# Token attention: maxima 18 slots ahead of the scores, projections in later slots, and DVE's order within a slot

## The chip, the cores and the metric

The kernel runs on one core of a Trainium2 chip. The metric is the device time of one execution in microseconds. Before the change, three runs gave 3392.06, 3395.21 and 3401.18 us; the median is 3395.21.

## What is computed

The reference takes an image batch of 2 x 128 channels x 48 x 48. A first block is a convolution with neighbourhood attention; then the 2304 positions of each image become tokens, and the token block follows: layer norm, attention with 8 heads, and a mixture of 8 experts. The change lies in the token attention alone:

```python
q = shape(hidden_states @ wq)
k = shape(hidden_states @ wk)
v = shape(hidden_states @ wv)
scores = jnp.einsum('bhqd,bhkd->bhqk', q, k)
scores = scores + compute_bias(rel_bias, S, S)
attn = jax.nn.softmax(scores.astype(jnp.float32), axis=-1).astype(scores.dtype)
out = jnp.einsum('bhqk,bhkd->bhqd', attn, v)
out = out.transpose(0, 2, 1, 3).reshape(B, S, N_HEADS * D_KV)
return out @ wo
```

The bias depends on the distance of two tokens alone, and is constant beyond a short reach on either side. Softmax needs the maximum of each query's scores before the exponentials.

## The kernel before

**Tiles.** A head of one image is a step: 2 images x 8 heads are the heads 0 to 15, called `n` where their scores are worked on and `m` (the next one) where they are prepared. The 2304 tokens are 18 tiles of 128 (`KT`) or 6 chunks of 384 queries (`BANDS`, `BAND`). A step is a list of 54 slots (`SLOTS`): 6 chunks times 9 pairs of key tiles (`PAIRS`). Slot `g` belongs to chunk `g // 9`.

**What a slot does.** PE scores a pair of key tiles against the chunk's queries (L1269 with the high parts, L1272 with low parts and a row that holds the negative maximum), finds a *unit* of maxima (`find_max`, L1260), and weighs the values of the pair two slots back (`weigh`, L1283, the lag is `LAG`). DVE adds the near bias to score tiles close to the diagonal (`add_near`, L1420) and reads the unit: near bias for some units (L1447), then a reduction (L1451). ACT takes the exponentials (L1383). A unit is one query tile against six key tiles; a head has 54 of them, 9 for each chunk, and they need one pair of PSUM banks, so a unit waits for the reduction of the one before.

**Maxima on their way.** When the 9 units of a chunk are read, DVE joins them (`join_max`, L1458 and L1462), and SP stores the column in memory, waits for it, and loads it back as a row into the query tile, twice (`max_rows`, L1189 and L1194). PE's first score of the chunk waits for the row (`row_in`).

**The shared bank.** The PSUM bank `a_x` serves the 12 projections of a head (`project`, L1253; ACT takes the high part, L1366 or L1369; DVE the rest, `split_proj`, L1474 for keys and L1476 for queries) and the 6 output products (`output`, L1291), one for each chunk, three slots behind the chunk's end. DVE divides the output by the row sum (`divide`, L1484 and L1488) and POOL adds it to the tokens. PE's next user of the bank waits for the split or the divide of the one before (`take`, L1302).

**What sets the order.** Each engine runs its own list; the tables say which slot does what. `PROJ` is the order of the projections as (1 for keys or 0 for queries, chunk), `PROJ_SLOT` their slots in the step before, `FIRST_MAX` the number of slots at a step's start that still find maxima of the step's own head, `QK_SLOT` the slot in which the next head's projection weights are split. `unit_at` (L1152) and `join_at` (L1158) turn a slot into a unit and a join. With `FIRST_MAX = 4`, units of the next head run from slot 4 on, 50 slots ahead of its scores.

**The steps.** `run` (L1103) begins with an opening step without scores, which prepares head 0. Then come head 0, loops over pairs of heads (three passes for image 0, two for image 1, with two heads between), and the last heads written out. Head 15 has no next head to prepare.

Of the kernel before, what the change touches and what calls it, by code (L numbers as in the profile page):

```python
# [26 lines left out]
BANDS = SIDE // BROWS  # L27
# [952 lines left out]
PAIRS = KT // 2  # L980
SLOTS = BANDS * PAIRS
UNITS = SLOTS
GROUPS = KT // (2 * CT)
LAG, P_RING = 2, 3

PROJ = [(1, 0), (1, 1), (0, 0), (1, 2), (1, 3), (0, 1), (1, 4), (1, 5), (0, 2), (0, 3), (0, 4), (0, 5)]
PROJ_SLOT = [0, 1, 2, 4, 5, 6, 7, 8, 9, 10, 11, 13]
FIRST_MAX = 4
QK_SLOT = 26
KEEP, OUT = 1, 3  # L990
ROWS = 16 * 2
ZC = P + 2
# [59 lines left out]
def attention_stage(env, x_hi, x_lo, tok, v_store, bias_store, max_store, w_head, w_o, w_f, loaded, expert_w):  # L1052
# [5 lines left out]
    with ExitStack() as ctx:  # L1058
# [98 lines left out]

        def join_at(n, m, a, g):  # L1158

            c, j = divmod(g, PAIRS)  # L1160
            if j != FIRST_MAX:
                return None
            if c == 0:
                return (n, a, BANDS - 1) if weighs(n) else None
            return (m, 1 - a, c - 1) if m is not None else None

        @block.sync
        def _(sp):
            def qk_load(m):
                if not isinstance(m, int) or m:  # L1170
                    sp.wait_ge(s["qk_lo"], 1 * m)
                sp.dma_start(qk_f[:, :], w_head[number(m) % H1]).then_inc(s["qk_in"], 16)

            def near_load(m, par):
                sp.dma_start(bias_m[par][:, :], bias_store[:, number(m) % H1, SUN:NB]).then_inc(bm_in[par], 16)

            def late_load(m, par):
                sp.dma_start(bias_s[par][:, :], bias_store[:, number(m) % H1, 0:SUN]).then_inc(bs_in[par], 16)
                sp.dma_start(vh[par][:, :, 0:D1], v_store[number(m) // H1, :, number(m) % H1]).then_inc(v_in[par], 16)

            def out_load(m, par):
                sp.dma_start(wo_f[par][:, :], w_o[number(m) % H1]).then_inc(wo_in[par], 16)

            def max_rows(m, par, c):

                sp.wait_ge(s["max_col"], BANDS * m + c + 1)
                if c or not isinstance(m, int) or m:
                    sp.wait_ge(s["row_in"], ROWS * BANDS * m + ROWS * c)
                sp.dma_start(max_store[c % 2].rearrange("k p -> p k"), m_neg[:, c % 2, :],  # L1189
                             allow_slow_non_contiguous=True).then_inc(s["turned"], 16)  # L1190
                sp.wait_ge(s["turned"], 16 * BANDS * m + 16 * (c + 1))
                row = max_store[c % 2].rearrange("k p -> (k p)").unsqueeze(0)
                for to in (D1, HALF + D1):
                    sp.dma_start(q_lm[par][to:to + 1, chunk(c)].bitcast(F32), row).then_inc(s["row_in"], 16)  # L1194

            def step(n, m, m_next, a):
                b = 1 - a
                if n is None:
                    qk_load(0)
                    near_load(0, 0)  # L1200
                    late_load(0, 0)
                    out_load(0, 0)
                    qk_load(1)
                    near_load(1, 1)
                    for to, w, done in zip(w_f, expert_w, loaded):
                        sp.dma_start(to[:, :, :], w).then_inc(done, 16)
                else:
                    if m is not None:
                        if left_over(n):
                            sp.wait_ge(s["weighted"], SLOTS * n)  # L1210
                        late_load(m, b)
                    if weighs(n):
                        max_rows(n, a, BANDS - 1)
                    if m is not None:
                        if left_over(n):
                            sp.wait_ge(s["z"], BANDS * n)
                        out_load(m, b)
                    if m_next is not None:
                        qk_load(m_next)
                        sp.wait_ge(s["max_read"], UNITS * n + UNITS)  # L1220
                        near_load(m_next, a)
                if m is not None:
                    for c in range(BANDS - 1):
                        max_rows(m, b, c)

            run(sp, step)
# [20 lines left out]
        def _(pe):  # L1247
# [46 lines left out]
            def step(n, m, m_next, a):  # L1294
                b = 1 - a

                free = []
                if left_over(n):
                    if weighs(n) and not (isinstance(n, int) and n == N - 1) or isinstance(n, int):
                        free.append((s["out"], BANDS * n - 1))  # L1300

                def take(evacuated):  # L1302

                    while free:
                        pe.wait_ge(*free.pop())
                    free.append(evacuated)

                if n is None:
                    pe.wait_ge(s["ready"], READY)
                for g in slots(n):  # L1310
                    c, j = divmod(g, PAIRS)
                    if j == OUT and has_before(n, c):
                        pn, pc = chunk_before(n, c)
                        take((s["out"], BANDS * pn + pc + 1))
                        if pc == 0:
                            pe.wait_ge(wo_in[a if c else b], 16 * (half(pn) + 1))
                        output(pn, a if c else b, pc)
                    if m is not None and g in PROJ_SLOT:
                        i = PROJ_SLOT.index(g)
                        if i == 0:  # L1320
                            pe.wait_ge(s["qk_lo"], 1 * m + 1)
                        take((s["proj_lo"], 2 * BANDS * m + i + 1))
                        project(m, b, i)
                    if weighs(n):
                        if g == 0:
                            pe.wait_ge(s["proj_lo"], 2 * BANDS * n + 2 * BANDS)
                        if j == 0:
                            pe.wait_ge(s["row_in"], ROWS * BANDS * n + ROWS * (c + 1))
                        score(n, a, g)
                    unit = unit_at(n, m, a, g)  # L1330
                    if unit is not None:
                        of, buf, u = unit
                        need = projected_for(u)
                        if of is m and (u == 0 or need > max(projected_for(v) for v in range(u))):
                            pe.wait_ge(s["proj_hi"], 2 * BANDS * m + need)
                        if u or left_over(of):
                            pe.wait_ge(s["max_read"], UNITS * of + u)
                        find_max(of, buf, u)
                    if g >= LAG and weighs(n):
                        if g == LAG:  # L1340
                            pe.wait_ge(v_in[a], 16 * (half(n) + 1))
                        weigh(n, a, g - LAG)
                    elif g < LAG and left_over(n):
                        weigh(n - 1, b, SLOTS - LAG + g)
# [4 lines left out]
        def _(act):  # L1349
# [38 lines left out]
            def step(n, m, m_next, a):  # L1388
                b = 1 - a
                if n is None:  # L1390
                    split_qk(m)
                for g in slots(n):
                    c, j = divmod(g, PAIRS)
                    if m is not None and g in PROJ_SLOT:
                        project(m, b, PROJ_SLOT.index(g))
                    if weighs(n):
                        if g == 0:
                            act.wait_ge(bs_in[a], 16 * (half(n) + 1))
                        exponentials(n, a, g)
                    if j == KEEP and has_before(n, c):  # L1400
                        keep_out(*chunk_before(n, c))
                    if m_next is not None and g == QK_SLOT:
                        split_qk(m_next)

            run(act, step)

# [1 line left out]
        def _(dve):  # L1408
# [86 lines left out]
            def step(n, m, m_next, a):  # L1495
# [2 lines left out]
                    split_qk(m)  # L1498
                for g in slots(n):
                    c, j = divmod(g, PAIRS)  # L1500
                    if weighs(n):
                        if g == 0:
                            dve.wait_ge(bs_in[a], 16 * (half(n) + 1))
                        add_near(n, a, g)
                    if m is not None and g in PROJ_SLOT:
                        split_proj(m, b, PROJ_SLOT.index(g))
                    unit = unit_at(n, m, a, g)
                    if unit is not None:
                        of, buf, u = unit
# [3 lines left out]
                    join = join_at(n, m, a, g)  # L1513
                    if join is not None:
                        join_max(*join)
                    if j == OUT and has_before(n, c):
                        divide(*chunk_before(n, c))
                    if m_next is not None and g == QK_SLOT:
                        split_qk(m_next)

            run(dve, step)

# [384 lines left out]
```

## Time and profile before

| | us |
|---|---|
| median of three runs | 3395.21 |
| the profiled execution | 3398.66 |
| its span on the core | 3396.8 |
| PE busy in the span | 2994.9 (88%) |
| DVE busy | 2016.4 (59%) |
| ACT busy | 1527.3 (45%) |
| POOL busy | 278.6 (8%) |
| first projection to first score | 772.65 to 882.86 |
| first score of head 0 to first score of head 15 | 882.86 to 2688.95 |

The opening step and the heads make up some 2000 us of the span; the convolution block lies ahead of them and the experts behind. Busy shares are means over stretches with different limits: what counts is, slot by slot, which wait of PE ends last. In a row of the order of time the columns are start, duration, engine, line, operation, output and inputs, shape and count, and, where the engine was idle just before, for how long and who ended it.

### The profile page before, as it was taken

What the parts mean: (1) busy time and instruction counts of PE and PEld (TensorE: products, weight loads), DVE (VectorE), ACT (ScalarE), POOL (GpSimd) and SP (SyncE); (2) the same over time, 40 slices, a digit from 0 to 9 for tenths busy, and PEclk for the clock granted to TensorE, in tenths of its full rate; (3) what the DMA queues carried; (4) which work ended last, traced back from release to release, by engine and by line L of the source; (5) the groups of instructions that cost most, each with busy time, mean ns of one, the idle gap of its engine ahead of it and who ended that gap; (6) DMA issues with size and microseconds to landing.
All of it is one profiled execution on the core that took longest, in us unless ns stands there. A gap on an engine that the chain in (4) does not pass through costs nothing. (4 is left out here: it accounts for less than half of the span.)

```text
span 3396.8 us, 53130 instructions
## 1 busy us (share of the span) xinstructions
PE 2994.9 (88%) x16684; PEld 1914.9 (56%) x16684; DVE 2016.4 (59%) x3853; ACT 1527.3 (45%) x2421; POOL 278.6 (8%) x332
## 2 busy tenths in 40 slices
PE   6578949874799999999999999989999996999999
PEld 5577838752344444444444444444444446988888
DVE  3422423235666666666666666666666517777777
ACT  2233234240344444444444545444444454555555
POOL 0000000130000000000000000000000001111111
PEclk9855965785799999999999999999999995999999
DMA  1360153042000000000000000000000000000000
GB/s 73 72 80 7 37 87 53 8 122 86 12 8 5 12 9 5 12 13 1 12 12 8 5 12 12 1 13 12 8 5 9 1 0 1 6 5 5 5 2 7
DMA packets 112845, 71.70 MB, mean 21 GB/s; under 512 B 80128, under 2 KB 106560, under 8 KB 111848
## 3 DMA queue, kind: packets, MB, share of 16 engines
q1 hardware_dynamic: 110056, 59.14, 7.7%
q0 software_dynamic: 2304, 9.44, 2.1%
q8 instruction: 126, 2.06, 0.4%
q14 instruction: 71, 0.58, 0.1%
q10 hardware_dynamic: 288, 0.48, 0.0%
HBM read 47.67 MB, written 21.36 MB: 20 GB/s over the span
## 5 line engine op out<-in xcount | busy, mean ns | idle before, releaser
L1383 ACT ACTIVATE a_p<-a_s,a_bias_s 128x768 f32<-128x768 f32 (+1 forms) x912 | 786.1, 867 | 796.5 <-PE a_s L1272 493.7
L1451 DVE TENSOR_REDUCE a_tm<-a_m 128x6 f32<-128x768 f32 x864 | 825.7, 956 | 186.6 <-PE a_m L1260 172.9
L1283 PE MATMUL a_o<-a_p,a_v 128*64 128x384 f32 x3456 | 752.6, 514 | 1.0 <-ACT a_of L1360 0.3
L1269 PE MATMUL a_s<-a_q_hh,a_k_hl 128*128 128x384 f32 x1728 | 515.8, 380 | 0.0
L1269 PEld LDWEIGHTS a_s<-a_q_hh,a_k_hl 128*128 128x128 f32 x1728 | 272.2, 190 | 352.9 <-issue 278.1
L1272 PE MATMUL a_s<-a_q_lm,a_k_hl 64*128 64x384 f32 x1728 | 384.9, 442 | 0.0
L1260 PE MATMUL a_m<-a_k_hl,a_q_hh 64*128 64x384 f32 x1728 | 327.1, 375 | 52.4 <-DVE a_tm L1451 52.4
L1272 PEld LDWEIGHTS a_s<-a_q_lm,a_k_hl 64*128 64x128 f32 x1728 | 161.8, 184 | 217.8 <-issue 217.8
L1283 PEld LDWEIGHTS a_o<-a_p,a_v 128*64 128x64 f32 x3456 | 171.7, 135 | 199.5 <-issue 197.1
L1420 DVE SCALAR_TENSOR_TENSOR a_s<-a_bias_s,a_s 128x155 f32<-128x155 f32 (+2 forms) x448 | 144.6, 362 | 207.5 <-PE a_s L1272 206.3
L1241 POOL TENSOR_TENSOR tok<-tok,a_ho 128x384 f32<-128x384 f32 x96 | 96.6, 1006 | 1925.8 <-DVE a_ho L1488 1925.8
L1755 DVE SCALAR_TENSOR_TENSOR e_wf<-e_g_ps,e_b,e_wf 128x384 f32<-128x384 f32 x288 | 177.9, 618 | 112.4 <-ACT e_wf L1715 86.9
L1715 ACT ACTIVATE e_wf<-e_h_ps 128x384 f32<-128x384 f32 x288 | 141.8, 492 | 224.5 <-PE e_h_ps L1677 224.5
L519 PE MATMUL n_sc<-n_q,n_k 104*128 104x60 f32 (+3 forms) x768 | 155.2, 378 | 90.6 <-DMA n_k<-qk_store 87.7
L1447 DVE TENSOR_TENSOR a_m<-a_m,a_bias_m 128x128 f32<-128x128 f32 (+2 forms) x640 | 129.2, 242 | 174.0 <-PE a_m L1260 173.5
L1260 PEld LDWEIGHTS a_m<-a_k_hl,a_q_hh 64*128 64x128 f32 x1728 | 169.6, 193 | 91.5 <-DVE a_tm L1451 68.5
L1761 DVE TENSOR_TENSOR e_alo<-e_wf,e_ahi 128x384 fp32r<-128x384 f32 x288 | 213.3, 741 | 0.0
L519 PEld LDWEIGHTS n_sc<-n_q,n_k 104*128 104x128 f32 x768 | 155.0, 305 | 95.4 <-DMA n_k<-qk_store 89.2
L1253 PE MATMUL a_x<-x_hi,a_qkhi 128*128 128x384 f32 x192 | 89.3, 465 | 93.7 <-DVE a_ho L1488 36.6
L1253 PEld LDWEIGHTS a_x<-x_hi,a_qkhi 128*128 128x128 f32 x192 | 37.6, 196 | 214.1 <-DVE a_k_hl L1474 79.7
L1722 ACT ACTIVATE e_ahi<-e_wf 128x384 fp32r<-128x384 f32 x288 | 148.7, 516 | 0.4 <-DVE e_wf L1755 0.4
L1366 ACT ACTIVATE a_k_hl<-a_x,cst 128x384 fp32r<-128x384 f32 x96 | 55.9, 582 | 191.0 <-PE a_x L1253 190.1
(231 smaller groups left out, 4242.5 us busy)
## 6 DMA issues: line engine op xcount, KB each, us to landing
n_q<-qk_store POOLq DMA_DIRECT2D x48, 192.0 KB, 13.3
n_k<-qk_store SPq DMA_DIRECT2D x48, 192.0 KB, 13.3
v_store<-v_sb SPq DMA_DIRECT2D x6, 1152.0 KB, 5.1
a_v<-v_store SPq DMA_DIRECT2D x16, 432.0 KB, 3.7
e_wf<-w SPq DMA_DIRECT2D x3, 1536.0 KB, 9.7
a_q_lm<-max_store SPq DMA_DIRECT2D x192, 1.5 KB
t<-x SPq DMA_DIRECT2D x2, 1152.0 KB, 8.0
qk_store<-c_k_hi SPq DMA_DIRECT2D x12, 192.0 KB, 1.9
```

Of the source, the lines that this page charges most:

```text
L519: mm = pe.matmul(dst, k_aug[:, s, tile * TILE:(tile + 1) * TILE], q[:, r:r + nr, col:col + ncol], start=True, stop=True)
L1260: mm = pe.matmul(m_ps[:, k, 0:BAND], q_hh[b][rows(k), tile(qt)], every_other(k_hl[b], k, group), start=True, stop=True)
L1269: pe.matmul(s_ps[:, at + k, 0:BAND], k_hl[a][:, tile(2 * j + k)], q_hh[a][:, chunk(c)], start=True, stop=False)
L1272: mm = pe.matmul(s_ps[:, at + k, 0:BAND], k_hl[a][rows(k), tile(2 * j + k)], q_lm[a][rows(k), chunk(c)], start=False, stop=True)
L1283: mm = pe.matmul(o_ps[k * HALF:(k + 1) * HALF, 0, 0:BAND], vh[a][:, 2 * j + k, :], probs[:, 2 * (g % P_RING) + k, :], start=(j == 0), stop ...
L1383: ins = act.activation(probs[:, 2 * (g % P_RING) + first:2 * (g % P_RING) + last, :], s_ps[:, 2 * (g % 2) + first:2 * (g % 2) + last, 0:BA ...
L1420: dve.scalar_tensor_tensor(sc, bias_s[a][:, u0:u0 + near[1] - near[0]], bias_s[a][:, side:side + 1], sc, ALU.subtract, ALU.add).then_inc(s ...
L1451: dve.tensor_reduce(to, m_ps[:, :, 0:BAND].rearrange("p b (t x) -> p b t x", x=TILE), AX.X, ALU.max).then_inc(s["max_read"], 1)
L1715: act.activation(silu[:, i % 2, :], h_ps[:, i % 2, 0:BAND], ACT.Silu).then_inc(s["silu"], 1)
L1722: act.activation(a_hi[:, i % A_RING, :], a_f[:, i % A_RING, :], ACT.Copy).then_inc(s["hi"], 1)
L1755: dve.scalar_tensor_tensor(a_f[:, i % A_RING, :], g_ps[:, i % 2, 0:BAND], b3_sb[:, i:i + 1], silu[:, i % 2, :], ALU.add, ALU.mult).then_in ...
L1761: dve.tensor_tensor(a_lo[:, i % A_RING, :], a_f[:, i % A_RING, :], a_hi[:, i % A_RING, :].bitcast(F32), ALU.subtract).then_inc(s["lo"], 1)
```

## The change

The tables move the projections from slots 0 to 13 to slots 27 to 52, two or more apart, with the keys of chunks 4 and 5 ahead of the queries of chunk 1. `FIRST_MAX` becomes 36: only units 0 to 17 of the next head run in its predecessor's step (slots 36 to 53), the other 36 in the head's own slots 0 to 35. A chunk's maxima are joined at the first slot of the chunk before it (chunk 0's at slot 45 of the step before). SP's list follows: it handles chunk 1's row first, then the loads for the next head, then the rows of chunks 2 to 5, the near bias and chunk 0 of the next head. The weights are split at slot 8 for the head that is projected in the same step. PE's first user of the shared bank in a step waits for the last split of the step before. In DVE's slot, divide and split now come ahead of the near additions.

```diff
-PROJ = [(1, 0), (1, 1), (0, 0), (1, 2), (1, 3), (0, 1), (1, 4), (1, 5), (0, 2), (0, 3), (0, 4), (0, 5)]
-PROJ_SLOT = [0, 1, 2, 4, 5, 6, 7, 8, 9, 10, 11, 13]
-FIRST_MAX = 4
-QK_SLOT = 26
+PROJ = [(1, 0), (1, 1), (0, 0), (1, 2), (1, 3), (1, 4), (1, 5), (0, 1), (0, 2), (0, 3), (0, 4), (0, 5)]
+PROJ_SLOT = [27, 29, 31, 33, 35, 37, 40, 42, 44, 46, 50, 52]
+FIRST_MAX = 4 * PAIRS
+QK_SLOT = 8
...
         def join_at(n, m, a, g):
 
-            c, j = divmod(g, PAIRS)
-            if j != FIRST_MAX:
+            if g % PAIRS:
                 return None
-            if c == 0:
-                return (n, a, BANDS - 1) if weighs(n) else None
-            return (m, 1 - a, c - 1) if m is not None else None
+            c = (g - FIRST_MAX) // PAIRS - 1
+            if c < 0:
+                return (n, a, BANDS + c) if weighs(n) else None
+            return (m, 1 - a, c) if m is not None else None
+
+        ROWS_OF_M = (SLOTS - FIRST_MAX) // PAIRS - 1
...
-                else:
+                elif weighs(n):
+                    max_rows(n, a, ROWS_OF_M)
                     if m is not None:
                         if left_over(n):
                             sp.wait_ge(s["weighted"], SLOTS * n)
                         late_load(m, b)
-                    if weighs(n):
-                        max_rows(n, a, BANDS - 1)
-                    if m is not None:
                         if left_over(n):
                             sp.wait_ge(s["z"], BANDS * n)
                         out_load(m, b)
                     if m_next is not None:
                         qk_load(m_next)
-                        sp.wait_ge(s["max_read"], UNITS * n + UNITS)
+                    for c in range(ROWS_OF_M + 1, BANDS):
+                        max_rows(n, a, c)
+                    if m_next is not None:
                         near_load(m_next, a)
                 if m is not None:
-                    for c in range(BANDS - 1):
+                    for c in range(ROWS_OF_M):
                         max_rows(m, b, c)
...
                 free = []
-                if left_over(n):
-                    if weighs(n) and not (isinstance(n, int) and n == N - 1) or isinstance(n, int):
-                        free.append((s["out"], BANDS * n - 1))
+                if weighs(n):
+                    free.append((s["proj_lo"], 2 * BANDS * n + 2 * BANDS))
+                elif left_over(n):
+                    free.append((s["out"], BANDS * n - 1))
...
                 for g in slots(n):
                     c, j = divmod(g, PAIRS)
+                    if j == OUT and has_before(n, c):
+                        divide(*chunk_before(n, c))
+                    if m is not None and g in PROJ_SLOT:
+                        split_proj(m, b, PROJ_SLOT.index(g))
                     if weighs(n):
                         if g == 0:
                             dve.wait_ge(bs_in[a], 16 * (half(n) + 1))
                         add_near(n, a, g)
-                    if m is not None and g in PROJ_SLOT:
-                        split_proj(m, b, PROJ_SLOT.index(g))
...
-                    if j == OUT and has_before(n, c):
-                        divide(*chunk_before(n, c))
-                    if m_next is not None and g == QK_SLOT:
-                        split_qk(m_next)
+                    if n is not None and m is not None and g == QK_SLOT:
+                        split_qk(m)
```

In the changed file the same lines stand two or three numbers later. **PE, end of the opening step.** The maxima (`a_m`), a projection (`a_x` from `x_hi` and the weights) and the first scores of head 0 (`a_s`), before:

```order
L1253 MATMUL a_x<-x_lo,a_qkhi 128x384
L1260 MATMUL a_m<-a_k_hl,a_q_hh 128x384 x82
L1253 MATMUL a_x<-x_hi,a_qkhi 128x384
L1253 MATMUL a_x<-x_hi,a_qklo 128x384
L1253 MATMUL a_x<-x_lo,a_qkhi 128x384
L1269 MATMUL a_s<-a_q_hh,a_k_hl 128x384 x2
```

and now:

```order
L1262 MATMUL a_m<-a_k_hl,a_q_hh 128x384 x4
L1255 MATMUL a_x<-x_hi,a_qkhi 128x384
L1255 MATMUL a_x<-x_hi,a_qklo 128x384
L1255 MATMUL a_x<-x_lo,a_qkhi 128x384
L1262 MATMUL a_m<-a_k_hl,a_q_hh 128x384 x4
L1271 MATMUL a_s<-a_q_hh,a_k_hl 128x384 x2
```

The 82 matmuls in a row (41 units) ahead of the first score have shrunk to 4 (2 units), and no projection of the next head stands directly ahead of it.

**PE, an output and the projection behind it.** Before, slots 3 and 4 of head 1 (`ISA` is a wait against a register's value):

```order
L1291 MATMUL a_x<-a_wof0,a_of 128x130 x3
L1267 ISA
L1269 MATMUL a_s<-a_q_hh1,a_k_hl1 128x384 x2
L1272 MATMUL a_s<-a_q_lm1,a_k_hl1 128x384 x2
L1337 ISA
L1260 MATMUL a_m<-a_k_hl1,a_q_hh1 128x384 x2
L1278 ISA
L1283 MATMUL a_o<-a_p,a_v1 64x384 x2
L1305 ISA
L1253 MATMUL a_x<-x_hi,a_qkhi 128x384
```

and now the same slots:

```order
L1293 MATMUL a_x<-a_wof0,a_of 128x130 x3
L1269 ISA
L1271 MATMUL a_s<-a_q_hh1,a_k_hl1 128x384 x2
L1274 MATMUL a_s<-a_q_lm1,a_k_hl1 128x384 x2
L1340 ISA
L1262 MATMUL a_m<-a_k_hl1,a_q_hh1 128x384 x2
L1280 ISA
L1285 MATMUL a_o<-a_p,a_v1 64x384 x2
L1269 ISA
L1271 MATMUL a_s<-a_q_hh1,a_k_hl1 128x384 x2
```

The projection behind the output, with its wait for the bank (L1305), has gone; the next slot's score follows.

**DVE, divide, split and near additions.** Before, slots 11 to 13 of head 0 (`a_s` near addition, `a_q_lm1` split, `a_tm` reduction of the maximum, `a_rec` and `a_ho` divide):

```order
L1420 SCALAR_TENSOR_TENSOR a_s<-a_bias_s0,a_s 128x283
L1420 SCALAR_TENSOR_TENSOR a_s<-a_bias_s0,a_s 128x155
L1476 TENSOR_TENSOR a_q_lm1<-a_x,a_q_hh1 128x384
L1451 TENSOR_REDUCE a_tm<-a_m 128x2x3
L1420 SCALAR_TENSOR_TENSOR a_s<-a_bias_s0,a_s 128x27
L1451 TENSOR_REDUCE a_tm<-a_m 128x2x3
L1484 RECIPROCAL a_rec<-a_x 128x3
L1488 TENSOR_TENSOR a_ho<-a_x,a_rec 128x384
```

and now slots 30 and 31 of head 0:

```order
L1487 RECIPROCAL a_rec<-a_x 128x3
L1491 TENSOR_TENSOR a_ho<-a_x,a_rec 128x384
L1454 TENSOR_REDUCE a_tm<-a_m 128x2x3
L1479 TENSOR_TENSOR a_q_lm1<-a_x,a_q_hh1 128x384
L1423 SCALAR_TENSOR_TENSOR a_s<-a_bias_s0,a_s 128x27
L1423 SCALAR_TENSOR_TENSOR a_s<-a_bias_s0,a_s 128x155
L1454 TENSOR_REDUCE a_tm<-a_m 128x2x3
```

The divide stands ahead of its slot's reduction, the split ahead of its slot's near additions.

## Rows read from the trace of the kernel before

**Rows 1.** Stretches: length, busy PE, PEld, DVE, ACT, POOL (counts), granted clock, DMA.

```profile
772.00:882.90 110.90, 50.85 (x140) 25.51 (x141) 64.03 (x114) 6.79 (x14) 0.00 (x0) 0.50 0.15 51
882.90:897.20 14.30, 11.82 (x39) 6.30 (x37) 7.69 (x19) 6.45 (x8) 0.00 (x0) 0.52 0.23 42
1003.50:2689.00 1685.50, 1609.24 (x8568) 766.00 (x8566) 1127.37 (x2310) 819.63 (x1063) 84.57 (x84) 0.99 0.05 9
```

**Rows 2.** Order of time, PE, end of the opening step: unit 18, first score.

```profile
822.13 0.69 PE L1260 MATMUL a_m<-a_k_hl,a_q_hh 64*128 64x384 f32 x2 [1.15 <-DVE a_tm L1451]
...
882.86 0.84 PE L1269 MATMUL a_s<-a_q_hh,a_k_hl 128*128 128x384 f32 x2
```

**Rows 3.** Waits of PE, 883 to 2689 us: total, times, longest.

```profile
PE a_x L1253 <- DVE a_ho L1488: 36.6, 29, 1.8
PE a_x L1253 <- DVE a_k_hl L1474: 16.1, 27, 1.4
PE a_x L1253 <- issue: 14.9, 3, 5.1
PE a_x L1291 <- DVE a_q_lm L1476: 8.6, 15, 0.7
```

**Rows 4.** Order of time, PE, head 8: outputs, projections, scores.

```profile
1860.90 0.94 PE L1291 MATMUL a_x<-a_wof,a_of 128*128 128x130 f32 x6
1861.59 0.59 PE L1269 MATMUL a_s<-a_q_hh,a_k_hl 128*128 128x384 f32 x2
...
1874.55 0.44 PE L1253 MATMUL a_x<-x_hi,a_qkhi 128*128 128x384 f32 x1
...
1876.96 0.44 PE L1253 MATMUL a_x<-x_hi,a_qkhi 128*128 128x384 f32 x1
...
1889.06 0.51 PE L1269 MATMUL a_s<-a_q_hh,a_k_hl 128*128 128x384 f32 x2
...
1964.95 0.61 PE L1269 MATMUL a_s<-a_q_hh,a_k_hl 128*128 128x384 f32 x2
...
1965.78 0.34 PE L1260 MATMUL a_m<-a_k_hl,a_q_hh 64*128 64x384 f32 x2
...
1968.72 0.62 PE L1269 MATMUL a_s<-a_q_hh,a_k_hl 128*128 128x384 f32 x2
```

**Rows 5.** Order of time, DVE and PE, head 8, slots 12 and 13.

```profile
1886.73 0.96 DVE L1451 TENSOR_REDUCE a_tm<-a_m 128x6 f32<-128x768 f32 x1
...
1887.61 0.17 DVE L1484 RECIPROCAL a_rec<-a_x 128x3 f32<-128x3 f32 x1
1887.81 0.56 DVE L1488 TENSOR_TENSOR a_ho<-a_x,a_rec 128x384 f32<-128x384 f32 x1
1888.42 0.44 PE L1253 MATMUL a_x<-x_hi,a_qkhi 128*128 128x384 f32 x1 [0.93 <-DVE a_ho L1488]
```

**Rows 6.** Order of time, PE, head 15: two scores without a unit between.

```profile
2778.64 0.62 PE L1269 MATMUL a_s<-a_q_hh,a_k_hl 128*128 128x384 f32 x2
...
2780.37 0.62 PE L1269 MATMUL a_s<-a_q_hh,a_k_hl 128*128 128x384 f32 x2
```

**Rows 7.** Order of time, PE, back edge of the first loop.

```profile
1247.57 0.68 PE L1253 MATMUL a_x<-x_hi,a_qkhi 128*128 128x384 f32 x1 [5.08 <-issue]
```

**Rows 8.** Groups by form, DVE, 1003.5 to 2689 us: busy, mean ns, idle before.

```profile
L1447 DVE TENSOR_TENSOR a_m<-a_m,a_bias_m 128x128 f32<-128x128 f32 x252 | 74.3, 295 | 113.9 <-PE a_m L1260 113.4
...
L1474 DVE TENSOR_TENSOR a_k_hl<-a_x,a_k_hl 64x256 fp32r<-64x256 f32 x84 | 35.4, 422 | 31.3 <-ACT a_k_hl L1366 30.3
...
L1474 DVE TENSOR_TENSOR a_k_hl<-a_x,a_k_hl 64x128 fp32r<-64x128 f32 x84 | 24.2, 288 | 15.7 <-ACT a_k_hl L1366 14.4
```

**Rows 9.** Waits of SP's queue, whole span: total, times, longest.

```profile
SPq L1194 <- DMA max_store<-a_mn: 776.7, 96, 9.3
...
SPq L1188 <- DMA a_q_lm<-max_store: 69.4, 29, 3.2
```

**Rows 10.** Line 1189, the stores of the maxima: time to landing.

```profile
DMA to landing us min/median/max: 7.8/8.3/9.8
```

More of the change, by code:

```diff
@@ L1515, in step @@
                         join_max(*join)
-                    if j == OUT and has_before(n, c):
-                        divide(*chunk_before(n, c))
-                    if m_next is not None and g == QK_SLOT:
-                        split_qk(m_next)
+                    if n is not None and m is not None and g == QK_SLOT:
+                        split_qk(m)
             run(dve, step)
```

## The prediction

> **What bounds the kernel now.** I read the stretches first, then the waits of PE, then the order of time in single slots. In the attention stage PE is the bound: over fourteen heads it is busy 1609.24 us of 1685.50 at a granted clock of 0.99, while DVE is busy 1127 and ACT 820 [rows 1]. The exception is the opening step, which has no scores: there PE is busy 50.85 us of 110.90 at clock 0.50 [rows 1], and before each maximum it waits over 1 us for DVE's reading of the one before [rows 2]. In the heads PE's waits are nearly all for one thing, the single bank a_x, which projections and output products share: 36.6 us for the divide, 16.1 for the split of keys, 8.6 for the split of queries, 61.3 together; beside them 14.9 us in three pieces that wait for nothing in the program [rows 3].
>
> **What a head would take without these waits.** Head 8 from its slot 13 to its slot 53 has no projection: 1968.72 - 1889.06 = 79.66 us for 40 slots and four outputs. An output adds 1861.59 - 1860.90 = 0.69 us, so a slot is (79.66 - 2.76) / 40 = 1.92 us, small waits for near tiles included; the barest is half of 1968.72 - 1964.95, 1.88 [rows 4]. A slot with a projection is 1876.96 - 1874.55 = 2.41 [rows 4], so a projection adds 0.52. A head of 54 slots, 6 outputs and 12 projections is then 103.7 + 4.1 + 6.2 = 114.1 us. Fifteen heads, from 882.86 [rows 2] to the end of the third stretch at 2689 [rows 1], take 1806.1, against 15 x 114.1 = 1711: 95 us are lost, of which 61.3 + 14.9 are idle [rows 3]; the rest is work at the low clock behind idle time (a projection matmul of 0.68 us instead of 0.44 [rows 4, 7]) and small waits.
>
> **Part 1, the opening.** It now holds 18 units of the maximum instead of 50. Unit 18 starts at 822.13, the first score at 882.86: 60.7 us hold 32 units and one projection [rows 2]. The removed units are bound by the chain from matmul to reduction and back, so all of it lies on PE's path. Against it, five projections instead of four stand ahead of the first unit, so one unit is no longer hidden in a projection's round trip: about 1.5 us. Saved: 59 (57 to 61). Chunk 0's row has nine units, over 15 us, to arrive; its trip is priced under the slower rival.
>
> **Part 2, the end.** Head 15 now has 36 units instead of 4. Its slots without one take 2780.37 - 2778.64 = 1.73 us [rows 6], with one 1.92: 32 x 0.19 = 6 us added (5 to 9).
>
> **Part 3, the projections and the divide.** With two slots or more between projections, a split is over before the next projection asks for the bank; the two that come right behind an output (slots 31 and 40) ask for it after a whole slot. Now DVE is late because of its order: in slot 12 of head 8 the reduction of the maximum (0.96) runs ahead of the reciprocal and the multiply, and PE's next projection stands idle 0.93 us [rows 5]. The two take 0.76 us together, from 1887.61 to the multiply's end, so with the divide first they fit in the whole slot, 1.9 us, that lies between. So I count the 61.3 us of bank waits as gone. Of the 95 us there remains:
> - The three idle pieces of 5 us at the loops' back edges stay: 14.9, and about 1 us each of low clock behind them, 18 in all [rows 3, 7].
> - Head 0 starts at clock 0.52 for 14.3 us [rows 1]; before, projections and waits filled part of it, now only plain slots do. At half speed at most 6.9 us are lost; I take 6.
> - DVE gets a new crowd. A split ahead of the near additions delays the reduction of the maximum behind them by up to 0.71 us for keys (0.42 + 0.29), somewhat less for queries, and a near maximum adds 0.30 [rows 8]. PE asks for a reduction about 1.5 us after its matmul (1.88 less the matmul's 0.34 [rows 4]), and a plain one holds DVE 0.96 of that, so each meeting costs a few tenths at most. They meet in slots 31, 33, 42 and 52 (near score tiles) and 33, 35, 37, 46 and 50 (near maxima); slots 12 and 21 have a divide ahead of near tiles. No row of before shows these meetings in this order; I bound them from below by nothing and from above by 3 us a head, some 0.3 us in each of ten slots, and take 1.5 as the middle, since half of the meetings have a long slot around them: 22 us over 15 heads (0 to 45).
> - Waits for nothing else: the loads for the next head move behind the row of chunk 1 on SP's queue, but have most of a head to land, and the split of the weights at slot 8 comes 19 slots before its use. Nothing.
>
> Saved in the heads: 95 - 18 - 6 - 22 = 49. With DVE's bounds and none to 6.9 us for head 0's clock it is 25 to 77.
>
> **The sum.** 59 - 6 + 49 = 102 us. The profiled execution took 3398.66 us, so 3297; it stood 3.45 us above the median of the three runs, 3395.21, and against that it is 3293. Between the two I write 3295.
>
> **Rivals.**
> *The row arrives too late (slower).* The maxima of a chunk go through memory to become a row of the query tile. They are joined now at the first slot of the chunk before, so nine slots, 9 x 1.92 + 0.69 = 18.0 us, must hold the rest of that slot up to the join on DVE, and the trip. The matmul of the maximum ends 1.17 us into a slot [rows 4], its reduction takes 0.96 [rows 5] and the short join follows: 2.9 by an estimate, with the hand-overs. The trip is 8.3 us median and 9.8 at most for the store [rows 10], 0.5 to issue, and up to 3.2 for the two row loads, for which SP was seen to wait [rows 9]. That is 12.0, at worst 13.5, against 15.1 left. Before, there were 50 slots, so such a wait can't have shown. If the trip took over 15.1 us, each of 95 chunks would wait; past 16.2 us the whole 102 us is eaten. At 18 us the kernel would take 3295 + 95 x 2.9 = 3570. Against it stands that no store of the 96 took 9.9 us; for it, that SP handles the trips one after another, with the next head's loads between them. Chance 0.04.
> The Trainium skill, DMA: Bandwidth & Descriptors, section on the anatomy of one DMA, puts a fixed cost of about 2.0 us on a DMA of any size (its fit is for the GpSimd path). By it, an estimate of the trip is 4.5 us and this rival has no chance, with the sum the same. The trace disagrees: the store takes 8.3 us [rows 10], so I keep the chance.
> *DVE becomes the bound in the second half of a head.* If the meetings cost not 1.5 but 5 us a head, 52 us more, the heads give nothing back and only the opening is left: 3347. For it: in slot 33 a split, a near tile, a near maximum and a reduction follow each other, with 0.71 + 0.30 + 0.96 us for the split, the maximum and the reduction alone [rows 5, 8]. Against: it is busy two thirds of the time [rows 1] and has free slots between. Chance 0.08.
> *The opening does not get shorter.* If PE's first score had to wait for chunk 0's row after all, the change would do there little of what it says; with 20 us lost to it the sum is 82: 3315. Chance 0.05.
> *The back edges vanish too.* If the 5 us were due to the projection standing first in a head, 18 us more go: 3277. Chance 0.10; nothing in the rows names a cause for these waits.
>
> **How the numbers follow.** The forecast has the remaining 0.73. Its bounds give 57 - 9 + 25 = 73 to 61 - 5 + 77 = 133 us, 3324 down to 3264. The range 3264 to 3332 takes in the third and fourth rival and part of the second. Faster by over 0.3% (10 us, what a measurement of this kernel can tell): all but the slower rival and a little, 0.95; within 0.3%: 0.02; slower: 0.03.
>
> **What would show it.** In the profile of the changed kernel: first score some 50 us after the first projection instead of 110; in the heads no wait of PE on the divide above a few us in total, and a wait on a_tm of the maxima of some 20 us that was 1.8; slots after the opening of 1.9 us with 2.4 in every second one of the second half; three idle pieces of 5 us again; head 15 some 6 us longer. A wait of PE for the row's DMA, or waits on a_tm above 60 us, would make the prediction wrong.

## The result, and the profile after

The changed kernel takes 3288.11 us (median of 4 runs, 3281.85 to 3289.25) beside 3394.27 for the kernel before on the same chip: a ratio of 0.968, 95% interval 0.9661 to 0.9699. The forecast was 3295, with a gain of 102 us; the gain is 106. The profiled executions divide it: their spans are 3396.8 and 3286.8 us, 110.0 apart.

| part of the span (us) | before | after | saved | forecast |
|---|---|---|---|---|
| up to the first projection | 772.65 | 768.69 | 4.0 | none (not touched) |
| first projection to first score | 110.21 | 49.31 | 60.9 | 59 |
| first score of head 0 to that of head 15 | 1806.1 | 1753.3 | 52.8 | 49 |
| head 15 and all behind it | 707.9 | 715.5 | -7.6 | -6 |

The 4.0 us ahead of the first projection are scatter: up to there all twelve kernels of this document are alike, and their profiled executions reach it after 765.0 to 773.7 us.

The points of time are in PE's order of time of the changed kernel: the first projection, the last unit of the opening and head 0's first score, an edge of a loop, and head 15's first score and that of its slot 53.

```profile
768.69 0.66 PE L1255 MATMUL a_x<-x_hi,a_qkhi 128*128 128x384 f32 x1 [16.66 <-DVE a_qklo L1496]
...
817.39 0.69 PE L1262 MATMUL a_m<-a_k_hl,a_q_hh 64*128 64x384 f32 x2 [1.42 <-DVE a_tm L1454]
818.00 1.01 PE L1271 MATMUL a_s<-a_q_hh,a_k_hl 128*128 128x384 f32 x2
...
1170.71 1.00 PE L1271 MATMUL a_s<-a_q_hh,a_k_hl 128*128 128x384 f32 x2 [2.85 <-issue]
...
2571.28 0.62 PE L1271 MATMUL a_s<-a_q_hh,a_k_hl 128*128 128x384 f32 x2
...
2674.12 0.62 PE L1271 MATMUL a_s<-a_q_hh,a_k_hl 128*128 128x384 f32 x2
```

The score at 818.00 follows its unit at once: nobody waits for chunk 0's row. From head 15's first score to its slot 53 it is 2674.12 - 2571.28 = 102.84 us; before it was 2785.52 - 2688.95 = 96.57, so the 32 units more cost 6.3:

```profile
2688.95 0.62 PE L1269 MATMUL a_s<-a_q_hh,a_k_hl 128*128 128x384 f32 x2
...
2785.52 0.62 PE L1269 MATMUL a_s<-a_q_hh,a_k_hl 128*128 128x384 f32 x2
```

The stretches of the changed kernel, in the columns of [rows 1]: the opening, the start of head 0, fourteen heads, head 15.

```profile
770.00:818.00 48.00, 26.02 (x69) 14.24 (x69) 26.14 (x50) 6.42 (x12) 0.00 (x0) 0.50 0.27 105
818.00:832.00 14.00, 13.31 (x50) 6.12 (x48) 8.21 (x17) 5.79 (x7) 0.00 (x0) 0.63 0.08 3
936.20:2571.30 1635.10, 1613.53 (x8571) 765.18 (x8569) 1128.50 (x2311) 819.87 (x1065) 84.29 (x84) 1.00 0.06 9
2571.30:2676.00 104.70, 104.44 (x544) 46.23 (x544) 54.85 (x114) 51.44 (x64) 6.03 (x6) 1.00 0.02 1
```

In the heads PE's busy time is what it was (1613.53 beside 1609.24, as in [rows 1]), in a stretch 50 us shorter. What went is idle time. All of PE's waits from 818 to 2571 us that the listing names, against [rows 3]:

```profile
PE a_m L1262 <- DVE a_tm L1454: 9.3, 36, 1.4
PE a_s L1271 <- issue: 8.6, 3, 3.0
PE a_s L1271 <- ACT a_p L1386: 0.5, 1, 0.5
```

No wait for the divide or a split is left: 61.3 us are gone. (Of the 9.3 us for the reduction, 1.4 belong to the opening's last unit, at 817.39.) The three pieces at the loops' edges have shrunk from 14.9 to 8.6 us. The trip of the maxima, which SP's queue waits for, is as long as in [rows 9], 773.9 / 96 = 8.1 us for a store:

```profile
SPq L1196 <- DMA max_store<-a_mn: 773.9, 96, 9.6
```

One meeting on DVE, in the order of time of DVE and PE (slot 33 of head 7): slot 33's projection, its split, near additions, a near maximum, a reduction; then slot 34, and further on a divide.

```profile
1708.12 0.44 PE L1255 MATMUL a_x<-x_hi,a_qkhi 128*128 128x384 f32 x1
...
1709.55 0.73 DVE L1477 TENSOR_TENSOR a_k_hl<-a_x,a_k_hl 64x256 fp32r<-64x256 f32 x2 [0.76 <-ACT a_k_hl L1369]
...
1710.20 0.23 DVE L1423 SCALAR_TENSOR_TENSOR a_s<-a_bias_s,a_s 128x27 f32<-128x27 f32 x1
1710.35 0.41 DVE L1450 TENSOR_TENSOR a_m<-a_m,a_bias_m 128x128 f32<-128x128 f32 x2
...
1710.53 0.62 PE L1271 MATMUL a_s<-a_q_hh,a_k_hl 128*128 128x384 f32 x2
1710.80 0.96 DVE L1454 TENSOR_REDUCE a_tm<-a_m 128x6 f32<-128x768 f32 x1
...
1711.81 0.44 PE L1262 MATMUL a_m<-a_k_hl,a_q_hh 64*128 64x384 f32 x2 [0.28 <-DVE a_tm L1454]
...
1713.60 0.51 PE L1271 MATMUL a_s<-a_q_hh,a_k_hl 128*128 128x384 f32 x2
...
1722.45 0.94 PE L1293 MATMUL a_x<-a_wof,a_of 128*128 128x130 f32 x6
...
1723.42 0.18 DVE L1487 RECIPROCAL a_rec<-a_x 128x3 f32<-128x3 f32 x1 [0.25 <-PE a_x L1293]
1723.64 0.56 DVE L1491 TENSOR_TENSOR a_ho<-a_x,a_rec 128x384 f32<-128x384 f32 x1
```

The reduction starts at 1710.80, and PE, back at its next unit, stands idle 0.28 us; from its score to the next, behind slot 35's projection, slot 34 takes 1713.60 - 1710.53 = 3.07 us, where 2.41 were reckoned for a slot with a projection [rows 4]. In the mean of heads 7, 8, 9 and 13, slots 34, 36 and 43 take 2.9 to 3.1 us, while slots 41, 45 and 51, which end with a projection too, take 2.5: the time goes behind splits that share their slot with near work (33, 35 and 42). Further down the divide waits for the output alone (0.25 us), no longer behind a reduction as in [rows 5].

### The profile page after: what moved, and what is told of

Same layout as the page of the kernel before. It is cut to its first block and busy times, and to the rows that moved or that the text cites. A ratio compares the mean times of both kernels' runs of the same rounds, so it can differ in the third digit from the quotient of the medians.

```text
span 3286.8 us, 53073 instructions
## 1 busy us (share of the span) xinstructions
PE 2979.7 (91%) x16684; PEld 1905.9 (58%) x16684; DVE 2016.4 (61%) x3853; ACT 1525.9 (46%) x2421; POOL 278.2 (8%) x332
## 5 line engine op out<-in xcount | busy, mean ns | idle before, releaser
L1262 PE MATMUL a_m<-a_k_hl,a_q_hh 64*128 64x384 f32 x1728 | 320.0, 367 | 30.0 <-DVE a_tm L1454 23.8
L593 ACT ACTIVATE n_p<-n_sc,hscale 128x496 f32<-128x496 f32 x96 | 64.8, 675 | 153.0 <-PE n_sc L519 152.9
L1803 POOL TENSOR_TENSOR t<-t,e_wf 128x384 f32 (+1 forms) x96 | 97.6, 1017 | 450.3 <-DVE e_wf L1772 450.3
L1693 PE MATMUL e_z_ps<-e_ahi,e_whi 128*128 128x384 f32 x288 | 107.0, 372 | 25.3 <-DVE e_alo L1764 25.3
```

Of the source, the lines that this page charges most:

```text
L1262: mm = pe.matmul(m_ps[:, k, 0:BAND], q_hh[b][rows(k), tile(qt)], every_other(k_hl[b], k, group), start=True, stop=True)
L1693: mm = pe.matmul(z_ps[:, e % 2, 0:BAND], ws[2][:, i, :], a[:, i % A_RING, :], start=(f == 0 and k == 0), stop=(f == FT - 1 and k == 2))
```

## The experiments

Theory: DVE's late turn at the shared bank cost 61 us, the opening's units 59, and new meetings on DVE give part back. The prediction had the spread of the projections free the bank together with DVE's order; the first rival here is that one of the two does it alone. "Heads" below is head 0's first score to head 15's (1806.1 before, 1753.3 after), "opening" first projection to first score (110.2 and 49.3). The waits of PE are listed for the heads of each kernel, so the windows begin and end with these two scores.

### DVE's order alone, in the kernel before

```diff
                 for g in slots(n):
+                    if j == OUT and has_before(n, c):
+                        divide(*chunk_before(n, c))
+                    if m is not None and g in PROJ_SLOT:
+                        split_proj(m, b, PROJ_SLOT.index(g))
                     if weighs(n):
...
                         add_near(n, a, g)
-                    if m is not None and g in PROJ_SLOT:
-                        split_proj(m, b, PROJ_SLOT.index(g))
...
-                    if j == OUT and has_before(n, c):
-                        divide(*chunk_before(n, c))
```

> The kernel before with only DVE's order changed: divide and split first in a slot, all tables as before. My theory has the bank's waits (61 us) come from DVE being late, so the order alone should take back the 37 us of the divide and some of the split's, less new meetings with near tiles in slots 0, 1, 10, 11: 3394 - 40 = about 3354, and PE's wait on the divide under 10 us. The rival has the crowding of the projections as the cause, so that the order alone brings little: 3385 to 3395, with the waits moved to the splits.

Measured: 3329.38 us, ratio 0.9809 (0.9793 to 0.9826), 65 us saved. The heads are 63 shorter (1743.2); the opening stays at 110.2. The two first scores, and the first three of PE's waits from 879 to 2622 us:

```profile
879.23 0.84 PE L1269 MATMUL a_s<-a_q_hh,a_k_hl 128*128 128x384 f32 x2
...
2622.39 0.62 PE L1269 MATMUL a_s<-a_q_hh,a_k_hl 128*128 128x384 f32 x2
```

```profile
PE a_x L1253 <- issue: 15.4, 3, 5.3
PE a_m L1260 <- DVE a_tm L1451: 1.9, 8, 0.2
PE a_x L1253 <- DVE a_k_hl L1474: 1.3, 1, 1.3
```

With the projections as crowded as before (ten of the twelve within slots 0 to 10), the bank is free when PE asks: of 61.3 us 1.3 are left. The spacing was not needed, and more was saved than expected.

### The divide alone, in the kernel before

The first two added lines of the diff above, and the last two removed ones.

> The kernel before with the divide alone moved first. The whole order gave 65 us: PE's waits on the divide were 37 us of the 61, on the splits 25. If the two parts add: 3394 - 40 = 3354, and PE's waits on the splits of some 25 us stay in rows. If the divide carries all: 3330.

Measured: 3351.99 us, ratio 0.987 (0.9855 to 0.9886); heads 1758.7. PE's waits from 884 to 2643 us, its first three:

```profile
PE a_x L1253 <- DVE a_k_hl L1474: 16.4, 28, 1.4
PE a_x L1253 <- issue: 15.8, 3, 5.3
PE a_x L1291 <- DVE a_q_lm L1476: 8.5, 15, 0.7
```

The wait for the divide is gone and those for the splits stand as in [rows 3]. The waits add. In time the divide's turn is worth 45 us (47 in the heads), which leaves some 20 of the 65 (16 in the heads) for the split's; the split alone was not run in this kernel.

### The change with the split behind the near additions

```diff
                     if j == OUT and has_before(n, c):
                         divide(*chunk_before(n, c))
-                    if m is not None and g in PROJ_SLOT:
-                        split_proj(m, b, PROJ_SLOT.index(g))
                     if weighs(n):
...
                         add_near(n, a, g)
+                    if m is not None and g in PROJ_SLOT:
+                        split_proj(m, b, PROJ_SLOT.index(g))
```

> The changed kernel with the divide first in DVE's slot as changed, but the split behind the near additions as before. Only slots 31, 33, 42 and 52 have both. If the split's new place is one of the meetings that cost 1.8 us a head, part of them goes: heads of about 115.3 instead of 115.9, 3288 - 8 = 3280. If the split's place is free with spread projections: 3286 to 3290. If the split first is needed: above 3292.

Measured: 3302.14 us, ratio 0.9723 (0.971 to 0.9736): 14 us more than the change, where a gain was expected. PE's first wait from 816 to 2585 us, which was 9.3 in the change, and the same meeting in the order of time:

```profile
PE a_m L1262 <- DVE a_tm L1454: 18.1, 51, 1.4
```

```profile
1715.52 0.44 PE L1255 MATMUL a_x<-x_hi,a_qkhi 128*128 128x384 f32 x1
...
1716.60 0.44 PE L1274 MATMUL a_s<-a_q_lm,a_k_hl 64*128 64x384 f32 x2
...
1717.08 0.25 DVE L1423 SCALAR_TENSOR_TENSOR a_s<-a_bias_s,a_s 128x27 f32<-128x27 f32 x1 [1.09 <-PE a_s L1274]
...
1717.37 0.72 DVE L1477 TENSOR_TENSOR a_k_hl<-a_x,a_k_hl 64x256 fp32r<-64x256 f32 x2
...
1718.45 0.96 DVE L1454 TENSOR_REDUCE a_tm<-a_m 128x6 f32<-128x768 f32 x1
...
1719.46 0.44 PE L1262 MATMUL a_m<-a_k_hl,a_q_hh 64*128 64x384 f32 x2 [0.53 <-DVE a_tm L1454]
```

DVE stands idle 1.09 us for the scores, which PE issues behind the projection, and the split, ready before, starts 1.85 us after the projection instead of 1.43. The near addition to the scores does come sooner (1.56 us after the projection instead of 2.08), but the reduction, on which PE waits, follows 2.93 instead of 2.68 after it, and PE waits 0.53 instead of 0.28. So here a split that goes first fills part of DVE's idle time: it delays the near addition, but not the reduction, as I had supposed.

### The change with DVE's old order

The first diff above, turned round, in the changed kernel.

> The changed kernel with DVE's old order: near additions, then split, reduction, and the divide last. If the divide's place frees the bank, PE waits about 1 us behind the outputs of slots 30 and 39 (slots 31 and 40), 30 us over 15 heads, less what the meetings give back: 3288 + 20 = 3308. If the spacing of the projections alone does it, the order is free and the meetings go: 3288 or up to 15 us less.

Measured: 3339.59 us, ratio 0.9842 (0.9825 to 0.9858): 51 us more than the change, where 20 were expected. Heads 1803.5; PE's waits from 821 to 2625 us, its first two:

```profile
PE a_x L1255 <- DVE a_ho L1491: 30.5, 30, 1.1
PE a_m L1262 <- DVE a_tm L1454: 16.4, 41, 1.4
```

Spacing alone does not free the bank: twice a head the projection right behind an output (slots 31 and 40) still waits a whole 1 us for the divide. It does clear the waits for the splits, 24.7 us before: none is left in the list. The split behind the near additions accounts for 14 (last experiment), the divide's turn for the other 37.

### The maxima alone, with the projections in their old slots

```diff
-FIRST_MAX = 4
+FIRST_MAX = 4 * PAIRS
...
-            c, j = divmod(g, PAIRS)
-            if j != FIRST_MAX:
+            if g % PAIRS:
                 return None
...
+            c = (g - FIRST_MAX) // PAIRS - 1
...
-                    for c in range(BANDS - 1):
+                    for c in range(ROWS_OF_M):
```

The joins and SP's list follow as in the change; DVE's order is the old one.

> The maxima alone: 18 slots ahead, with SP's new list, but projections in slots 0 to 13 and DVE's order as before. My theory: the opening is 60 us shorter and head 15 is 6 us longer, the heads as before with 61 us of bank waits: 3394 - 54 = 3340. Rival: the maxima's new slots meet the crowded projections on DVE (near maxima now in slots 3, 4, 5 and 12, 13, 14), the heads get longer by 1 us or more each: above 3355.

Measured: 3358.8 us, ratio 0.9894 (0.9877 to 0.991), 35 saved where 54 were expected. The heads are as before (1808.6), the end 6.7 longer, and the opening takes 65.4 us, not 49: with all projections ahead of the units, the two no longer overlap. The edges shrink here too, to 7.8 us in three pieces, although a projection stands first behind them as before.

### The change with the projections back in their old slots

```diff
-PROJ = [(1, 0), (1, 1), (0, 0), (1, 2), (1, 3), (1, 4), (1, 5), (0, 1), (0, 2), (0, 3), (0, 4), (0, 5)]
-PROJ_SLOT = [27, 29, 31, 33, 35, 37, 40, 42, 44, 46, 50, 52]
-FIRST_MAX = 4 * PAIRS
-QK_SLOT = 8
+PROJ = [(1, 0), (1, 1), (0, 0), (1, 2), (1, 3), (0, 1), (1, 4), (1, 5), (0, 2), (0, 3), (0, 4), (0, 5)]
+PROJ_SLOT = [0, 1, 2, 4, 5, 6, 7, 8, 9, 10, 11, 13]
+FIRST_MAX = 4 * PAIRS
+QK_SLOT = 26
```

With the tables, PE's wait for the bank at a step's start and the place of the weights' split go back to what they were.

> The changed kernel with the projections back in slots 0 to 13 (and the weights split at 26): maxima and DVE's order stay. By the theory that has come out of the order alone (heads of 114.5 us with crowded projections), spreading them is worth nothing in the heads: 15 heads in about 1737 us against 1753, but the opening holds 12 projections and then 18 units one after another, 65 us instead of 49: 3288 - 16 + 16 = 3288. The rival, that the spacing is needed once the maxima stand in the head's own slots: heads above 1753 us, so 3305 or more.

Measured: 3286.85 us, ratio 0.9683 (0.9667 to 0.9699): the same as the change. The heads are 19.7 us shorter (1733.6) and the opening 16.1 longer (65.4). The two first scores:

```profile
833.93 0.52 PE L1271 MATMUL a_s<-a_q_hh,a_k_hl 128*128 128x384 f32 x1
...
2567.49 0.62 PE L1271 MATMUL a_s<-a_q_hh,a_k_hl 128*128 128x384 f32 x2
```

So the new slots of the projections cost in the heads what they bring in the opening.

### Projections in slots where DVE has room

```diff
-PROJ_SLOT = [27, 29, 31, 33, 35, 37, 40, 42, 44, 46, 50, 52]
+PROJ_SLOT = [15, 16, 18, 19, 23, 27, 28, 29, 40, 44, 49, 51]
```

> The changed kernel with the 12 projections in slots 15, 16, 18, 19, 23, 27, 28, 29, 40, 44, 49 and 51, where neither a near score tile nor a near maximum stands (weights still split at slot 8). If the 1.8 us a head over the waitless 114.1 are the meetings on DVE, some 1.4 of them go: 3288 - 20 = 3268. If they are the near tiles' own price, which was there before, or the pairs of adjacent projections wait for the bank again, 3280 to 3295.

Measured: 3275.14 us, ratio 0.9654 (0.9638 to 0.967). The heads fall to 1732.3, 21 us or 1.4 a head below the change; the opening, which the expectation left out, rises by 6.5 to 55.8. PE's waits from 825 to 2557 us, its first two:

```profile
PE a_s L1271 <- issue: 9.2, 3, 3.4
PE a_m L1262 <- DVE a_tm L1454: 3.7, 12, 1.1
```

Only part of the 21 us was visible as a wait on the reduction (9.3, now 3.7); the rest shows in the slots' lengths alone. With idle pieces too short for the list, PE's idle time in the heads (length less busy time) goes from 23.1 to 13.0 us.

### A table for the opening and one for the heads, and no loops

```diff
-PROJ_SLOT = [27, 29, 31, 33, 35, 37, 40, 42, 44, 46, 50, 52]
+OPENING_SLOT = [27, 29, 31, 33, 35, 37, 40, 42, 44, 46, 50, 52]
+HEAD_SLOT = [15, 16, 18, 19, 23, 27, 28, 29, 40, 44, 49, 51]
...
+                PROJ_SLOT = OPENING_SLOT if n is None else HEAD_SLOT
```

The last line stands in the lists of PE, ACT and DVE alike.

> Two tables: the change's projection slots in the opening step, where they overlap the units, and the free slots (15, 16, 18, 19, 23, 27, 28, 29, 40, 44, 49, 51) in the heads. The two gains lie in different stretches and should add: opening 49 instead of 56 us, heads 1732: 3275 - 6.5 = 3268. If the clock's return or the first head takes it back: 3275.

Measured: 3267.49 us, ratio 0.9625 (0.9609 to 0.9642), opening 49.3, heads 1732.6: both gains at once. The second kernel also writes the heads out:

```diff
-            step(0, 1, 2, 0)
-            for img, last in ((0, H1 - 2), (1, N - 4)):
-                with eng.Fori(img * H1 // 2, last // 2) as it:
...
+            for n in range(N + 1):
+                step(n, n + 1 if n + 1 < N else None, n + 2 if n + 2 < N else None, n % 2)
```

> As the two tables, with the loops over pairs of heads written out, so that no engine branches back. If the three idle pieces of PE at the back edges, about 3 us each plus the low clock behind them, come from the branch, 15 us go: 3253. If they come from what lies there (rows, loads), nothing changes: 3268; and if straight code itself has to wait somewhere, more than 3268.

Measured: 3255.63 us, ratio 0.9583 (0.9566 to 0.9601), the best version, 32 us under the change. Its heads take 1719.1 us, and PE's waits from 820 to 2539 us are these two:

```profile
PE a_m L1252 <- DVE a_tm L1446: 1.6, 2, 1.4
PE a_s L1261 <- ACT a_p L1377: 0.5, 1, 0.5
```

The edges went with the loops: 13.5 us in the heads, of which 8.8 had been idle (the end is 2.5 longer, 717.0 against 714.6, which no run explains). The Trainium skill, Runtime: NRT & Kernel Launch, section on instruction fetch mechanics, says that a taken branch to a target outside the fetched window stalls the engine; the trace agrees so far as the stall is there with a loop and gone without. That fetching is the cause no run shows: with the branch went all else that a loop brings.

### The store of the maxima done twice

```diff
-                sp.wait_ge(s["turned"], 16 * BANDS * m + 16 * (c + 1))
+                sp.wait_ge(s["turned"], 32 * BANDS * m + 32 * c + 16)
+                sp.dma_start(max_store[c % 2].rearrange("k p -> p k"), m_neg[:, c % 2, :],
+                             allow_slow_non_contiguous=True).then_inc(s["turned"], 16)
+                sp.wait_ge(s["turned"], 32 * BANDS * m + 32 * (c + 1))
```

> The changed kernel with each chunk's maxima stored twice, one store after the other has landed, so that the trip of a row is 8.3 us longer: some 20.4 us against 15.1 that nine slots leave. By my sum PE waits 5.3 us for each of 95 chunks, 500 us: 3790. If the slack is larger than I think by 3 us, 200 us: 3490; if the rows are not waited for at all, 3288.

Measured: 3736.15 us, ratio 1.1003 (1.098 to 1.1026) to the kernel before, 448 us more than the change. PE's waits from 820 to 2991 us, its first two, and SP's two waits for the stores:

```profile
PE a_s L1274 <- DMA a_q_lm<-max_store: 271.1, 82, 6.1
PE a_s L1274 <- issue: 25.6, 7, 6.1
```

```profile
SPq L1199 <- DMA max_store<-a_mn: 843.4, 96, 10.1
SPq L1194 <- DMA max_store<-a_mn: 747.6, 95, 9.2
```

Now the row is late, at 82 of the 90 chunks in this stretch, 3.3 us each time; all 15 heads together take 417.7 us more, 4.6 a chunk, since PE's clock also falls (0.91 over the heads, 0.99 in the change). A store more is about 8.3 us (747.6 / 95 = 7.9 of waiting and 0.4 to issue), so the row had 8.3 - 4.6 = 3.7 to 8.3 - 3.3 = 5.0 us to spare in the change; forecast were 15.1 - 12.0 = 3.1. The traces show the room directly, too: in the change SP issues a chunk's second row load 7.6 us (median) ahead of the chunk's first score, 4.8 at the least; with the store doubled, where PE waits for it, 2.9. That leaves 4.7 us of room in the usual chunk and some 2 in the tightest. By an estimate from the 2.0 us that the Trainium skill, DMA: Bandwidth & Descriptors, gives for one DMA in its section on the anatomy of one DMA (a fit for the GpSimd path), a second store would have gone unnoticed; the trace, with SP's stores, disagrees.

## Why the prediction was right, and where it was not

**The opening.** Right: 60.9 saved against 59. The maxima's shift alone saves 45 of it; the other 16 come from projections that run between units instead of ahead of them, which two kernels with the old slots lack (65.4 us each). The prediction had this in one number, with 1.5 us for the only unit that it saw lose its place between projections, and left open how much the projections' slots bring by themselves.

**The end.** 6.3 against 6 up to slot 53. The table's 7.6 has 1.3 more, which lies within the scatter: with the loops kept and the store single, the end takes 707.9 to 708.9 us in the three kernels without the shift and 714.6 to 715.5 in the seven with it.

**The bank's waits.** The size was right (61.3 to none), the reason half wrong. The step that failed is "with two slots or more between projections, a split is over before the next projection asks for the bank" as a condition of the gain. DVE's order alone brings the waits down to 1.3 with projections in nearly every slot up to 13. The spacing without the order does clear the splits' 24.7 us, as the sentence says, but keeps 30.5 us of waits for the divide and makes the heads only 5 us shorter (1803.5 against 1808.6 with the maxima alone). Beside the order the new slots bring the heads nothing and cost them about 20 us.

**The meetings.** Forecast 1.5 us a head. A usual head is 115.9 us (2571.28 - 818.00 = 1753.3 over 15, less the edges' 13 and head 0's 2), against 114.1 reckoned: 1.8. The kernel with projections in free slots gives 1.4 of it back, so the term was right in size; as the middle of bounds from 0 to 3, it was so in part by luck. The other 0.4 is the reckoned head itself: without loops it takes 114.5 (1719.1 less head 0's 2, over 15). Its 0.52 for a projection is not what its rows give, 2.41 - 1.92 = 0.49, which moves a head by under 0.4. Wrong was the thought behind it that a split ahead of the near additions costs time against the other order: it saves 14 us, as DVE would stand idle for the scores meanwhile. Wrong too was the sign to look for, some 20 us of waits on the reduction: the listing names 9.3, with 1.4 of the opening in it.

**The edges.** Forecast 6 us each, 18; measured some 4.5 each (13.5 between the two kernels with two tables, with loops and without). They are idle some 3 us where the maxima are shifted (means of 2.6 to 3.2 in seven kernels with loops, the doubled store aside) and 5.0 to 5.3 where they are not (the kernel before and the two with DVE's order changed in it). What stands first behind the edge is not the reason, since two of the seven still have a projection there. Why they shrink stays open.

**Head 0.** Forecast 6, measured 2.3 above a usual head. The clock was at its lower level, 1.2 GHz, for about 10 of the first 14 us (a mean of 0.63 in the stretch shown), not for nearly all of them. Left out of the reckoning was that head 0 has two weighings and an output less to do. By an estimate that gives back 2.3 us: 0.69 for the output [rows 4] and 0.8 for each weighing, as in the changed kernel one starts at 830.06 and the next score at 830.85. So the low clock itself cost some 4.6, not far from the 6.

**The sum.** That the heads came within 4 us of the forecast is in part luck: 4.5 us too much for the edges and 3.7 for head 0 stand against some 5 too little for usual heads (1.8 instead of 1.5, 15 times).

**The rivals.** *The row too late* is a real mechanism, as the doubled store shows, and its point was some 4 us away, about as far as reckoned. *DVE as the bound* would have needed 5 us a head. *The opening not shorter* did not happen. *The edges vanish* came half true, but its condition, a projection that stands first, is not the reason.

By parts, put on in this order, the gain is: DVE's order in a slot, 63; the maxima, 45 in the opening, less 8 at the end, and 10 in the heads (1743.2 to 1733.6), most of it at the edges; the projections' slots, 16 in the opening and -20 in the heads, which is nothing in sum. Together that is 106, the gain of the medians and of the spans without the scatter ahead. Another order divides it otherwise: without DVE's order the maxima's shift makes the heads 2.5 us longer (1806.1 to 1808.6) instead of 10 shorter.

## What to carry to other kernels

Where engines pass one buffer round, put its release first in the slot of the engine that works in order: what it would otherwise wait for (here the slot's scores) often comes later than the buffer's own data. Do one part of a change at a time before crediting it: the table that moved most instructions here was worth nothing. A step that fills the pipeline has other limits than the steps in it, and may have a table of its own.

## What the runs showed of the hardware

A loop's edge cost PE 2.6 to 5.3 us of idle time (means of each kernel), depending on the arrangement, for a reason that stays open; where it was 2.9, it cost about 4.5 us in all with the work at the lower clock behind it. Without loops it was gone. Doubling a store of 128 x 3 maxima, which takes 8.1 us, took the changed kernel from 3288 to 3736 us once some 4 us of room were used up, and PE's mean clock in the heads fell from 0.99 to 0.91.
